# Source and weighted one-hots made for five chunks at a time in the building stage of a graph and expert network

## The diff under test

Source and weighted one-hots get ten slots in place of five. VectorE makes those of five chunks in one tensor_tensor each: the source ones by comparing the row of column numbers with the node numbers, the weighted ones by multiplying the source ones by the edge values, after a wait for the source operation. The target one-hots stay one operation per chunk, in five slots, and their operation now raises the semaphore that TensorE waits for. The 512 columns of zeros move to another buffer, for room.

```diff
-        self.weighted = part(SHORT * P).rearrange("p (k d) -> p k d", d=P)
-        self.of_src = part(SHORT * P // 2).bitcast(F16).rearrange("p (k d) -> p k d", d=P)
+        self.weighted = part(STEP * P).rearrange("p (k d) -> p k d", d=P)
+        self.of_src = part(STEP * P // 2).bitcast(F16).rearrange("p (k d) -> p k d", d=P)
...
-        self.zeros = part(512)
+        self.zeros = c.w_area[:, 5120:5632]
...
+        self.sources = c.counter("source_onehots_ready")
+        self.x0 = self.sources.reserve(2 * self.trips)
...
+        shape = [P, SHORT, P]
         with dve.Fori(0, self.trips) as i:
-            for q in range(STEP):
-                at, k = bass.ds(STEP * i + q, 1), q % SHORT
-
-                dve.wait_ge(self.summed.sem, self.s0 + STEP * i + q - SHORT + 1)
-                dve.tensor_scalar(self.of_dst[:, k, :], self.iota16, c.last_in_chunk[:, at], None, ALU.is_equal)
-                dve.tensor_scalar(self.of_src[:, k, :], self.iota16[:, 0:P], c.edge_node[:, at], None, ALU.is_equal)
-                dve.tensor_scalar(self.weighted[:, k, :], c.iota[:, 0:P], c.edge_node[:, at],
-                                  c.edge_value[:, at], ALU.is_equal, ALU.mult).then_inc(self.onehot_ready.sem, 1)
+            for g in range(2):
+                first = SHORT * g
+                several, group = bass.ds(STEP * i + first, SHORT), slice(first, first + SHORT)
+
+                dve.wait_ge(self.summed.sem, self.s0 + STEP * i + first + SHORT - STEP)
+                dve.tensor_tensor(self.of_src[:, group, :], along(self.iota16[:, 0:P], SHORT),
+                                  c.edge_node[:, several].unsqueeze(2).broadcast_to(shape), ALU.is_equal
+                                  ).then_inc(self.sources.sem, 1)
+                dve.wait_ge(self.sources.sem, self.x0 + 2 * i + g + 1)
+                dve.tensor_tensor(self.weighted[:, group, :], self.of_src[:, group, :],
+                                  c.edge_value[:, several].unsqueeze(2).broadcast_to(shape), ALU.mult)
+                for k in range(SHORT):
+                    q = first + k
+
+                    dve.wait_ge(self.summed.sem, self.s0 + STEP * i + q - SHORT + 1)
+                    dve.tensor_scalar(self.of_dst[:, k, :], self.iota16, c.last_in_chunk[:, bass.ds(STEP * i + q, 1)],
+                                      None, ALU.is_equal).then_inc(self.onehot_ready.sem, 1)
```

More of the change, by code:

```diff
@@ L835, in tensor @@
             for j in range(3):
-                pe.matmul(region[:, 512 * j:512 * (j + 1)], self.of_src[:, k, :],
+                pe.matmul(region[:, 512 * j:512 * (j + 1)], self.of_src[:, q, :],
                           self.of_dst[:, k, 512 * j:512 * (j + 1)], start=False, stop=False,
@@ L840, in tensor @@
                 ahead = needs(n + STEP // 2)
-            pe.matmul(region[:, CUT + D:CUT + D + TAIL], self.of_src[:, k, :],
+            pe.matmul(region[:, CUT + D:CUT + D + TAIL], self.of_src[:, q, :],
                       self.of_dst[:, k, CUT:CUT + TAIL], start=False, stop=False, skip_group_check=True)
             pe.wait_ge(self.landed[q].sem, self.l0[q] + 16 * (n // STEP + 1))
-            pe.matmul(region[:, CUT:CUT + D], self.weighted[:, k, :], self.rows[:, q, :],
+            pe.matmul(region[:, CUT:CUT + D], self.weighted[:, q, :], self.rows[:, q, :],
                       start=False, stop=False, skip_group_check=True).then_inc(self.summed.sem, 1)
```

## The program it belongs to

```python
def _L0_gnn_ref(x, W, edge_vals, edge_row, edge_col):
    h = x @ W.T
    msgs = edge_vals[:, None] * h[edge_col]
    out = jax.ops.segment_sum(msgs, edge_row, num_segments=N_NODES)
    return out
...
    x = x + _L0_gnn_ref(_layernorm(x, axis=-1), L0_gnn_W, edge_weight, src, dst)
    x = x + _L0_ffn_ref(_layernorm(x, axis=-1)[None], ...)[0]
    x = x + _L1_gnn_ref(_layernorm(x, axis=-1), ..., src, dst, edge_weight1)
```

## Where the time went without the edit

| what | us |
|---|---|
| median of three runs | 3959.42 |
| profiled execution, own time | 3966.89 |
| its span in the trace | 3965.1 |
| building stage in the trace, first to last matmul (440 chunks) | 509.8 to about 1151 |
| TensorE busy from 509 to 1150 | 563.7 |
| VectorE busy from 509 to 1150 | 479.1 |
| GpSimd busy from 509 to 1150 | 450.2 |
| GpSimd, gathers of the stage (L795), mean of one | 1.03 |
| GpSimd waiting for TensorE's sums (L845), 510 to 1150 | 100.4 |
| GpSimd between gathers, issue, 510 to 1150 | 81.9 (251 times) |
| TensorE waiting for VectorE before the first chunk (L836) | 28.1 |

### Its profile

One profiled execution on the slowest core, in us unless ns is written; L12 is line 12 of the kernel. 1 busy time (PEld: TensorE's weight loads), 2 busy tenths in 40 slices (PEclk: granted clock), 3 DMA queues, 4 the chain that ended last, 5 costly groups with the idle time before them and its releaser, 6 DMA issues.

```text
span 3965.1 us, 55697 instructions
## 1 busy us (share of the span) xinstructions
PE 2902.4 (73%) x14757; PEld 2115.9 (53%) x14757; DVE 2177.5 (55%) x5453; ACT 1092.5 (28%) x2949; POOL 1384.8 (35%) x1395
## 2 busy tenths in 40 slices
PE   0195378888856976946929999999988937954584
PEld 0053345454536975835927544466757726943474
DVE  6999477777764434056784423244356473342544
ACT  0193123333313432024520143411014013421232
POOL 0477577777733422564000000001000175312162
PEclk9997689999976997975969999999999957976697
DMA  0250244444444754810018400077834826742176
GB/s 15 25 60 2 80 143 158 155 160 154 158 85 149 253 169 156 276 30 17 6 61 257 138 0 0 0 236 217 244 115 143 263 55 207 225 148 84 47 228 210
DMA packets 288295, 508.74 MB, mean 128 GB/s; under 512 B 64062, under 2 KB 161382, under 8 KB 287686
## 3 DMA queue, kind: packets, MB, share of 16 engines
q1 hardware_dynamic: 236374, 402.08, 33.2%
q0 software_dynamic: 51696, 103.76, 8.9%
HBM read 404.19 MB, written 101.51 MB: 128 GB/s over the span
## 4 chain that ended last, share of the span: by engine, by line
PE 70%; DVE 14%; issue 5%; DMA 4%; POOL 2%; ACT 2%; POOLq 1%; SPq 1%; DVEq 1%; ACTq 1%
PE psum L1017 19%; PE psum L1317 12%; PE psum L836 7%; PE psum L2582 6%; PE psum L845 6%; PE psum L2593 6%; PE psum L636 4%; PE psum L2139 4%; PE psum L1307 3%; DVE arena L517 1%; DVE big_b L422 1%; PE psum L1105 1%; POOLq L216 1%; POOL rows_by_slot L2378 1%; PE psum L2569 1%
## 5 line engine op out<-in xcount | busy, mean ns | idle before, releaser
L1017 PE MATMUL psum<-big_a_rounded,arena_rounded 128*128 128x512 f32 (+1 forms) x3125 | 765.0, 401 | 95.5 <-DMA arena_rounded<-adjacency 95.5
L1017 PEld LDWEIGHTS psum<-big_a_rounded,arena_rounded 128*128 128x128 f32 (+1 forms) x3125 | 576.5, 188 | 243.8 <-issue 100.5
L795 POOL DMA_INDIRECT big_b<-table,edge_row x440 | 453.0, 1030 | 182.8 <-PE psum L845 100.4
L1317 PE MATMUL psum<-w_area,arena 128*128 128x256 f32 (+2 forms) x1400 | 429.7, 444 | 18.9 <-ACT arena L1383 8.6
L836 PE MATMUL psum<-big_b 128*128 128x512 f16 x1320 | 371.5, 392 | 29.2 <-DVE big_b L812 28.1
L810 DVE TENSOR_SCALAR big_b<-big_b,last_in_chunk 128x1600 f16<-128x1600 f16 x440 | 300.0, 682 | 158.8 <-PE psum L845 125.3
L1055 POOL TENSOR_TENSOR big_b<-big_b,w_area 128x256 f32<-128x256 f32 (+1 forms) x75 | 56.8, 792 | 870.9 <-ACT w_area L1046 870.9
L1317 PEld LDWEIGHTS psum<-w_area,arena 128*128 128x128 f32 x1400 | 285.9, 237 | 137.8 <-issue 97.9
L845 PE MATMUL psum<-big_b 128*128 128x256 f32 x880 | 313.8, 440 | 0.0
L2582 PE MATMUL psum<-arena,big_b 128*128 128x128 f32 x2240 | 287.7, 281 | 21.5 <-issue 10.9
L2582 PEld LDWEIGHTS psum<-arena,big_b 128*128 128x128 f32 x2240 | 271.5, 197 | 27.5 <-issue 15.2
(11 more groups left out here) (432 smaller groups left out, 4518.3 us busy)
## 6 DMA issues: line engine op xcount, KB each, us to landing
arena_rounded<-adjacency SPq DMA_DIRECT2D x250, 384.0 KB, 3.8
big_b<-in_L_ffn_W_dram SPq DMA_DIRECT2D x112, 512.0 KB, 4.1
arena_rounded<-adjacency SPq DMA_DIRECT2D x125, 448.0 KB, 4.3
arena_rounded<-adjacency SPq DMA_DIRECT2D x125, 352.0 KB, 3.6
arena<-rows_by_slot SPq DMA_DIRECT2D x168, 129.0 KB, 2.4
adjacency<-big_b SPq DMA_DIRECT2D x25, 800.0 KB
adjacency<-big_b SPq DMA_DIRECT2D x25, 768.0 KB, 3.9
big_a<-outputs_by_token SPq DMA_DIRECT2D x24, 640.0 KB, 6.6
```

The costliest lines, as they stand in the source:

```text
L795: pool.indirect_dma_start(self.rows[:, k % STEP, :], None, c.table, bass.IndirectOffsetOnAxis(ap=c.edge_row[:, k:k + 1], axis=0)).then_inc ...
L1017: ins = pe.matmul(out, left, self.parts[:, s, :], start=s == 0, stop=last, skip_group_check=True)
L1317: ins = pe.matmul(bank[:, 0:hi - lo], self.columns[:, u % 2, b * P:(b + 1) * P], self.w[:, b, lo:hi], start=b == 0, stop=b == self.blocks - 1)
```

## On the chip

Change in run time: +0.82%.

The changed kernel took 3992.09 us (median of 4 runs, 3991.46 to 3992.45) against 3959.59 us for the kernel before in the same runs: ratio 1.0082, 95% interval 1.0065 to 1.0099. It is slower by 32.5 us. The forecast was 3960 us and no change.

A forecast was written before the change was run, and what follows sets the result against it. The prediction took TensorE to bound the building stage, with VectorE ahead: nothing for the 440 chunks, about 1 us more before the first, so 3959.4 + 1 = about 3960 us, range 3951 to 3969.

The forecast's parts named there:

- What bounds the stage: Building stage: TensorE bounds it, VectorE runs ahead, waiting 125.3 us; TensorE's only long idle is 75.4 us of issue.
- The forecast's one cost: Before the first chunk: five chunks' sources now precede it, 1.65 + 0.68 against 1.30, about 1 us more.
- The price of the operations: VectorE, building stage: two operations over 128x640 cost about 1.65 us per five chunks, replacing 3.07 us of short ones.
- so nothing starves: Group start, building stage: first target one-hot delayed 1.65 us, but TensorE still has about five chunks; no cost.
- the issue gap stays: TensorE, middle of every tenth chunk, at the region number load: the 75.4 us of issue stays unchanged.
- The rival that was named: Building stage: long two-input operations hold up GpSimd's gathers, up to 88 us, about 4047 us; slower side 0.13.
- The slower side: Whole kernel: slower by over 0.2%, chance 0.13; strongest way there was GpSimd's gathers held up.

## Afterwards

### Why the prediction was wrong

**What bounds the stage.** The prediction said TensorE bounds the stage, VectorE runs ahead, and TensorE's only long idle time is the one called issue, in the middle of the sixth chunk of each ten, where the program loads the next ten region numbers. That was right, and it stayed right after the change: the idle time grew from 75.4 to 96.0 us, but in the same 43 places. The forecast's one cost, about 1 us more before the first chunk, is not seen: TensorE's wait there was 28.4 us against 28.1.

**The price of the operations.** Two batch operations were put at 1.65 us from a row of the same shape; they took 0.832 + 0.825 us. VectorE's busy time in the stage fell by 58 us. Right, and worth nothing, since VectorE only waits longer: 125.3 us before, 232.7 us after.

**The step that failed.** The prediction said that the batch delays the first target one-hot of a group, but that TensorE still has about five chunks to do then, "so nothing starves", and that the issue gap stays, so the sum had nothing for it. It measured VectorE's lead against the array, where it is ample: the array starts the sixth chunk 3.4 us after its one-hots are ready before, 2.7 us after. But the wait for a one-hot is made by TensorE's sequencer, the part that waits on semaphores and hands matmuls to the array. It runs ahead of the array, and that lead was what hid part of the 5 us in which it loads region numbers and hands over nothing. The change made the sixth chunk's one-hots 0.65 us later (not the 1.65 us of the forecast: the chunk's own two short operations no longer stand ahead of the semaphore, and the batch begins before the sum that the target operation waits for). The sequencer was then held for them in 41 of 43 trips, as against 14, and began the load 2.13 us ahead of the array in place of 2.48. The smaller figure, 0.35 us of lead for 0.65 us of delay, is due to slack: in the kernel before, the sequencer passed that wait 0.43 us after the one-hots were ready, and in the changed kernel 0.12 us: 0.65 - 0.43 + 0.12 = 0.34.

**The main cause, shown.** The changed kernel is 0.82% slower because the batch's delay falls on the chunk behind whose one-hot the sequencer blocks to load registers. With the load moved one chunk ahead and nothing else, the changed kernel came to 1.0003 of the kernel before, and the same move on the kernel before gave 1.0003 too. One unused operation of 0.82 us ahead of the sixth chunk in the kernel before cost 0.56%, and in the trace 24.7 of the 27.5 us by which the change lengthened the stage; the same operation ahead of the eighth chunk cost nothing (0.9991). With the load in the first chunk, the first of the other batch, the changed kernel was again slow, 1.0084.

**The sum.** The stage grew by 27.5 us. Of these 20.7 us are idle time, 0.48 us a gap: 0.35 from the lost lead, and 0.13 from loads that took 2.12 us in place of 1.99 on average. Why they did stays open: single loads took 1.08 to 3.84 us, and the mean was also 2.07 and 2.09 in the two kernels with the load one chunk earlier, which were not slower. The other 6.8 us are TensorE's busy time, at a slower clock behind longer gaps. These are stretches of the kernel after around its 4.00 us gap: length, busy times as above, granted clock as the third number from the end.

```profile
572.00:574.60 2.60, 2.60 (x14) 1.34 (x12) 1.51 (x3) 2.49 (x6) 1.99 (x2) 1.00 0.58 203
574.60:578.50 3.90, 0.11 (x1) 0.00 (x0) 1.93 (x3) 0.09 (x1) 3.04 (x3) 1.00 0.71 225
578.50:581.90 3.40, 3.19 (x9) 1.89 (x10) 0.64 (x1) 0.00 (x0) 1.53 (x2) 0.50 0.16 54
581.90:585.00 3.10, 3.10 (x17) 1.70 (x16) 1.54 (x3) 0.00 (x0) 2.19 (x2) 1.00 0.25 78
```

After the idle time the clock stands at half, 1.2 of 2.4 GHz, for 3.4 us. Behind such gaps it stands at half for 54.6 us of the stage before and 68.3 us after (the stretch in which the stage begins left out); 13.7 us more at half speed are worth 6.8 us, as much as the busy time grew.

**The rival that was named.** The prediction put 13% on slower, by gathers held up beside the long operations, up to 88 us. Gathers did get longer, 1.03 to 1.10 us. The Trainium skill, "SBUF — State Buffer", section "SBUF: two separate sides", says that VectorE and GpSimd share a pair of ports, which one of them holds for a whole instruction when the VectorE operation has two inputs in SBUF and the GpSimd one reads SBUF. The longer gathers agree with it in direction, and no run here tells the port from other reasons. But they did not set the time: with gathers of 1.09 us (one unused operation ahead of the eighth chunk) the kernel was not slower at all. The slower side had too little weight, and for the wrong reason.

### What to carry to other kernels

An engine that is "far ahead" has to be far ahead of the consumer's sequencer, not of its array: where a matmul engine's program stops to load registers or numbers, idle time called "issue" can be the lead that was missing, and it then depends on who was waited for just before. So do not put a slow register load right behind a semaphore wait that comes late; let it follow an item that lies ready. And before batching a producer's work, look at which item of the consumer gets it later, not only at the sum of its time; here, relieving an engine that already waited for the bound one gained nothing (1.0003 with the load out of the way).

### What the runs showed of the hardware that was not expected

A load of ten values from SBUF into TensorE's registers took between 1.08 and 3.84 us in one stage, often about 1.08 or 2.40, and the ten register operations behind it 2.9 us more, so every ten chunks cost 1.9 us of gap even in the kernel before. One unused 0.82 us operation on VectorE in each ten chunks lengthened GpSimd's gathers from 1.03 to 1.09 or 1.11 us on average, with no effect on the time where it stood ahead of the eighth chunk.
